# Folding the address matrix into the route matrix beside the values, and queries and keys from high and low parts

## What was changed

The address matrix is transposed and multiplied with the three route matrices once, ahead of the first block (`fold`), so that scores come straight from the normalized tokens: no address matmul and no evacuation of it per block. The folded matrix (36 columns) stands beside the value weights (128 columns) in one matrix of 164 columns, and two matmuls of two token tiles each give scores and values together, in the two preparation banks. ScalarE copies the values out and VectorE the scores, in two parts each. Queries and keys, one float32 matmul each before, become three fp32r matmuls each, from a high and a low part of the weights and of the tokens. Several small tiles move into an SBUF area that is unused at this stage, and the counts of the bank semaphores follow.

```diff
+    SV = NR * L + P
...
-    xa, C3T = spare[0:DA, 0:NTOK], spare[0:L + 1, NTOK:2 * NTOK]
-    Z = sb("Z", [P, NT * NR, L])
-    Zr = sb("Zr", [P, NT * NR, L])
+    Pw, C3T, w_sv = spare[0:DA, 0:P], spare[0:L + 1, NTOK:2 * NTOK], spare[:, 2 * NTOK:2 * NTOK + SV]
+    qk_high, qk_low = sb("qk_high", [P, 2 * P], F32R)[:, :], sb("qk_low", [P, 2 * P], F32R)[:, :]
...
             def keep_scores(b):
-                v.wait_ge(bank_full[0], 4 * b + 2)
-                v.tensor_copy(Z[:, :, :].rearrange("p a e -> p (a e)"), prep_bank[0][:, 0:NT * NR * L]).then_inc(bank_free[0], 1)
-                v.wait_ge(bank_free[0], 4 * b + 2)
+                for pair in range(2):
+                    v.wait_ge(v_kept, 2 + 2 * b + pair + 1)
+                    v.tensor_copy(Z[:, pair * 2 * NR:(pair + 1) * 2 * NR, :].rearrange("p (k r) e -> p k (r e)", k=2),
+                                  prep_bank[1 - pair][:, 0:2 * SV].rearrange("p (k c) -> p k c", k=2)[:, :, 0:NR * L]).then_inc(bank_free[1 - pair], 1)
+                for pair in range(2):
+                    v.wait_ge(bank_free[1 - pair], (4 - pair) * b + 1 + pair)
...
             moments(1, 4)
+            v.wait_ge(qk_split, 1)
+            v.tensor_tensor(qk_low, wqkv[:, 0:2 * P], qk_high.bitcast(F32), ALU.subtract).then_inc(qk_split, 1)
             low_input(0)
             keep_scores(0)
...
-            def address(b):
-                act.wait_ge(bank_full[1], 4 * b + 1)
-                act.activation(xa[:, :], prep_bank[1][0:DA, :], ACT.Copy).then_inc(bank_free[1], 1)
+            def turn_address():
+                act.wait_ge(folded, 1)
+                act.activation(Pw[:, :], prep_bank[1][0:DA, 0:P], ACT.Copy).then_inc(v_kept, 1)
+
+            def fold():
+                act.wait_ge(folded, 2)
+                act.activation(qk_high, wqkv[:, 0:2 * P], ACT.Copy).then_inc(qk_split, 1)
+                act.activation(w_sv[:, 0:NR * L], prep_bank[1][:, P:P + NR * L], ACT.Copy)
+                act.activation(w_sv[:, NR * L:SV], wqkv[:, 2 * P:3 * P], ACT.Copy).then_inc(v_kept, 1)
+
+            def values(b):
+                for pair in range(2):
+                    act.wait_ge(bank_full[1 - pair], (4 - pair) * b + 1 + pair)
+                    act.activation(tok(v_all, b, pair * 2 * P, 2 * P).rearrange("p (k d) -> p k d", k=2),
+                                   prep_bank[1 - pair][:, 0:2 * SV].rearrange("p (k c) -> p k c", k=2)[:, :, NR * L:SV], ACT.Copy).then_inc(v_kept, 1)
...
-            def values(b):
-                act.wait_ge(bank_full[0], 4 * b + 4)
-                act.activation(tok(v_all, b), prep_bank[0], ACT.Copy).then_inc(bank_free[0], 1)
...
                     evacuate_norm(b)
-                if s == 5:
-                    address(b)
+                if s == 6:
+                    values(b)
...
+            turn_address()
             norm(0)
+            fold()
             evacuate_norm(0)
-            address(0)
+            values(0)
             high_weights(0)
...
-            def address(b):
-                pe.wait_ge(xnT_ready, b + 1)
-                mm(claim(b, 1)[0:DA, :], PwT[:, :], xnT[:, :]).then_inc(bank_full[1], 1)
-
-            def scores(b):
-                pe.wait_ge(bank_free[1], 4 * b + 1)
-                o = claim(b, 2)
-                for t in range(NT):
-                    last = mm(o[:, t * NR * L:(t + 1) * NR * L], xa[:, t * P:(t + 1) * P], UT[:, :])
-                last.then_inc(bank_full[0], 1)
+            def fold():
+                pe.wait_ge(proj_loaded, 16 * NPROJ)
+                nc.tensor.transpose(prep_bank[1][0:DA, 0:P], PwT[:, :], ident[:, :]).then_inc(folded, 1)
+                pe.wait_ge(v_kept, 1)
+                mm(prep_bank[1][:, P:P + NR * L], Pw[:, :], UT[:, :]).then_inc(folded, 1)
+
+            def scores_values(b, pair):
+                if pair == 0:
+                    pe.wait_ge(xnT_ready, b + 1)
+                if b == 0 and pair == 0:
+                    pe.wait_ge(v_kept, 2)
+                o = claim(b, 1 + pair)
+                for k in range(2):
+                    t = 2 * pair + k
+                    last = mm(o[:, k * SV:(k + 1) * SV], xnT[:, t * P:(t + 1) * P], w_sv[:, :])
+                last.then_inc(bank_full[1 - pair], 1)
 
             def queries_keys(b, w):
-                mm(claim(b, 3 + w), wqkv[:, w * P:(w + 1) * P], xnT[:, :]).then_inc(bank_full[1 - w], 1)
+                if b == 0:
+                    pe.wait_ge(qk_split, 2)
+                pe.wait_ge(bank_free[0], 3 * b + 1)
+                o = claim(b, 3 + w)
+                high, low = (t[:, w * P:(w + 1) * P] for t in (qk_high, qk_low))
+                mm(o, high, x_high[:, b % 2, :], stop=False)
+                mm(o, high, x_low[:, b % 2, :], start=False, stop=False)
+                mm(o, low, x_high[:, b % 2, :], start=False).then_inc(bank_full[1 - w], 1)
...
-            def values(b):
-                o = claim(b, 6)
-                for t in range(NT):
-                    last = mm(o[:, t * P:(t + 1) * P], xnT[:, t * P:(t + 1) * P], wqkv[:, 2 * P:3 * P])
-                last.then_inc(bank_full[0], 1)
...
                 if s == 4:
-                    address(b)
-                if s == 6:
-                    scores(b)
+                    scores_values(b, 0)
+                if s == 5:
+                    scores_values(b, 1)
                 if s == 10:
                     queries_keys(b, 0)
                 if s == 12:
                     queries_keys(b, 1)
                 if s == 16:
                     transpose_weights(b)
-                if s == 18:
-                    values(b)
                 if s == 20:
                     bias(b)
 
             pe.wait_ge(ident_loaded, 16)
+            fold()
             transpose_norm(0)
-            pe.wait_ge(proj_loaded, 16 * NPROJ)
-            address(0)
-            scores(0)
+            for pair in range(2):
+                scores_values(0, pair)
             queries_keys(0, 0)
             queries_keys(0, 1)
             transpose_weights(0)
-            values(0)
```

More of the change, by code:

```diff
@@ L166, in prepare_and_mix @@
     spare = m["qs"][:, 1, :, :].bitcast(F32).rearrange("p h n -> p (h n)")
-    xa, C3T = spare[0:DA, 0:NTOK], spare[0:L + 1, NTOK:2 * NTOK]
-    Z = sb("Z", [P, NT * NR, L])
-    Zr = sb("Zr", [P, NT * NR, L])
+    Pw, C3T, w_sv = spare[0:DA, 0:P], spare[0:L + 1, NTOK:2 * NTOK], spare[:, 2 * NTOK:2 * NTOK + SV]
+    qk_high, qk_low = sb("qk_high", [P, 2 * P], F32R)[:, :], sb("qk_low", [P, 2 * P], F32R)[:, :]
+    Z = spare[:, 3 * NTOK + 0 * NT * NR * L:3 * NTOK + 1 * NT * NR * L].rearrange("p (a e) -> p a e", e=L)
+    Zr = spare[:, 3 * NTOK + 1 * NT * NR * L:3 * NTOK + 2 * NT * NR * L].rearrange("p (a e) -> p a e", e=L)
     mx = sb("mx", [P, NT * NR, 8])
-    Zd = sb("Zd", [P, NT * NR, L])
-    Ex = sb("Ex", [P, NT * NR, L])
-    Mk = sb("Mk", [P, NT * NR, L])
+    Zd = spare[:, 3 * NTOK + 2 * NT * NR * L:3 * NTOK + 3 * NT * NR * L].rearrange("p (a e) -> p a e", e=L)
+    Ex = spare[:, 3 * NTOK + 3 * NT * NR * L:3 * NTOK + 4 * NT * NR * L].rearrange("p (a e) -> p a e", e=L)
+    Mk = spare[:, 3 * NTOK + 4 * NT * NR * L:3 * NTOK + 5 * NT * NR * L].rearrange("p (a e) -> p a e", e=L)
     Sm = sb("Sm", [P, NT * NR])
@@ L196, in prepare_and_mix @@
     rstd_ready = sem("rstd_ready")
+    folded, v_kept, qk_split = sem("folded"), sem("v_kept1"), sem("qk_split")
     h_bank_t, h_bank_g, h_bank_x = h_bank[:, 0:P], h_bank[:, P:2 * P], h_bank[:, 2 * P:3 * P]
@@ L524, in evacuate_norm @@
             def evacuate_norm(b):
-                act.wait_ge(bank_full[0], 4 * b + 1)
-                ge(act, bank_full[0], 4 * (b - 1) + 4)
+                act.wait_ge(bank_full[0], 3 * b + 1)
+                ge(act, bank_full[0], 3 * (b - 1) + 3)
+                ge(act, bank_full[1], 4 * (b - 1) + 2)
                 act.activation(xnT[:, :], prep_bank[0], ACT.Copy).then_inc(xnT_ready, 1)
@@ L531, in evacuate_norm @@
                 act.activation(x_high[:, b % 2, :], prep_bank[0], ACT.Copy).then_inc(x_high_ready, 1)
-            def address(b):
-                act.wait_ge(bank_full[1], 4 * b + 1)
-                act.activation(xa[:, :], prep_bank[1][0:DA, :], ACT.Copy).then_inc(bank_free[1], 1)
+            def turn_address():
[11 more added lines that the diff above has]
+                                   prep_bank[1 - pair][:, 0:2 * SV].rearrange("p (k c) -> p k c", k=2)[:, :, NR * L:SV], ACT.Copy).then_inc(v_kept, 1)
             def high_parts(b, w):
-                act.wait_ge(bank_full[1 - w], 4 * b + (2 if w == 0 else 3))
+                act.wait_ge(bank_full[1 - w], 4 * b + 2 if w == 0 else 3 * b + 3)
                 ge(act, parts_stored, STORES * b)
@@ L579, in norm @@
                 act.wait_ge(rstd_ready, 1 + (b > 0))
-                ge(act, bank_full[0], 4 * (b - 1) + 1)
+                ge(act, bank_full[0], 3 * (b - 1) + 1)
                 for t in range(NT):
@@ L586, in middle_part @@
```

(10 more changed lines are left out.)

## What the kernel has to compute

```python
xn = _layernorm(x)
qkv = xn @ w_qkv                      # queries, keys, values: 128 x 3*128, 16 heads of 8
attn = softmax(q @ k.T * SCALE) @ v @ w_proj + b_proj
xa = xn @ P_w.T                       # address: 64 x 128
for r in 1, 2, 3:                     # three routes, 12 experts, 64 features of address
    z = xa @ U_r.T
    C_r = dense(softmax(top3(z)))     # combine weights, zero off the top three
h = gelu(sum_e C_1[:, e] * (xn @ W1[e].T))
y = sum_e C_2[:, e] * (h @ W2[e].T) + C_3 @ b2
x = x + attn + y
...
# second block: attention with positions from gates, then a mixture of 14 routed and 2 shared experts
```

## Baseline

| what | us |
|---|---|
| median of 3 runs (lowest to highest) | 1044.71 (1042.1 to 1045.55) |
| profiled execution, its own time | 1044.94 |
| its span in the trace | 1043.2 |
| TensorE matmuls busy over the span (PE) | 872.7 (84%) |
| VectorE (DVE) | 825.7 (79%) |
| ScalarE (ACT) | 675.0 (65%) |
| GpSimd (POOL) | 414.6 (40%) |

### Profiler output for the unedited kernel

The page is one execution under the profiler, slowest core; times in us unless marked ns, Lnnn a source line. Parts: engine busy times, 40 slices in busy tenths (PEclk is TensorE's granted clock), DMA queues, the critical chain, the costliest instruction groups (busy, mean ns, idle before and its releaser), DMA issues. The chain is left out here.

```text
span 1043.2 us, 16740 instructions
## 1 busy us (share of the span) xinstructions
PE 872.7 (84%) x4904; PEld 482.6 (46%) x4904; DVE 825.7 (79%) x1878; ACT 675.0 (65%) x1474; POOL 414.6 (40%) x350
## 2 busy tenths in 40 slices
PE   3899999999689999999999999859897985888502
PEld 1677777775312222222222222236666874876401
DVE  5666667778779898887888898349869979987896
ACT  4787778875257777776777787847253876766220
POOL 4488787777350000000000000000277740877885
PEclk9799999999869999998999999969998998989755
DMA  4555543172162424242323330000012441543223
GB/s 153 117 117 117 115 102 84 43 159 82 32 200 67 104 60 91 61 87 66 71 59 74 68 68 2 2 19 1 11 51 80 125 115 47 115 91 73 34 27 99
DMA packets 98386, 80.57 MB, mean 77 GB/s; under 512 B 9650, under 2 KB 94720, under 8 KB 98048
## 3 DMA queue, kind: packets, MB, share of 16 engines
q1 hardware_dynamic: 87040, 71.17, 28.0%
q0 software_dynamic: 11264, 8.43, 4.6%
HBM read 46.13 MB, written 32.85 MB: 76 GB/s over the span
## 5 line engine op out<-in xcount | busy, mean ns | idle before, releaser
L938 DVE TENSOR_REDUCE mx<-banks 128x1 f32<-128x512 f32 x480 | 300.4, 683 | 45.2 <-PE banks L1058 44.0
L1017 ACT ACTIVATE probs<-banks 128x512 f32<-128x512 f32 x512 | 268.6, 601 | 99.2 <-PE banks L1058 98.1
L1058 PE MATMUL banks<-qs,ks 74*128 74x512 bf16 x512 | 160.2, 393 | 4.8 <-ACT probs L1017 4.6
L1458 POOL DMA_INDIRECT x_all<-ys,index x64 | 118.9, 1858 | 65.5 <-DMA ys<-yg 42.5
L566 ACT ACTIVATE w<-banks,C 128x128 f32<-128x128 f32 x384 | 109.6, 373 | 50.5 <-PE banks L646 46.3
L1058 PE MATMUL banks<-probs,vw 128*32 128x512 f32 x1024 | 139.6, 618 | 0.1
L908 POOL COPY vw<-v_all 128x512 f32<-128x512 f32 (+1 forms) x8 | 4.9, 611 | 273.0 <-PE banks L1058 273.0
L1058 PEld LDWEIGHTS banks<-qs,ks 74*128 74x128 bf16 x512 | 35.9, 97 | 156.4 <-ACT probs L1017 111.7
L1443 POOL DMA_INDIRECT xs<-rows,index x64 | 74.6, 1166 | 82.8 <-DVE gate_hi L1572 64.0
L334 POOL TENSOR_TENSOR w<-w 128x512 f32<-128x512 f32 x64 | 81.9, 1280 | 53.8 <-ACT w L566 45.1
L1973 PE MATMUL banks<-w,hid 128*128 (+1 forms) x616 | 81.1, 288 | 23.7 <-ACT hid L1846 23.6
(11 more groups left out here) (240 smaller groups left out, 1654.9 us busy)
## 6 DMA issues: line engine op xcount, KB each, us to landing
ks<-qk_parts SPq DMA_DIRECT2D x48, 192.0 KB
qs<-qk_parts SPq DMA_DIRECT2D x144, 64.0 KB
leading<-lead SPq DMA_DIRECT2D x64, 128.0 KB, 2.4
lead<-leading SPq DMA_DIRECT2D x32, 256.0 KB, 2.9
qk_parts<-lead SPq DMA_DIRECT2D x48, 128.0 KB, 2.4
xs<-zrow SPq DMA_DIRECT2D x10, 580.5 KB, 7.9
xg<-xs SPq DMA_DIRECT2D x22, 258.0 KB, 3.3
ys<-yg SPq DMA_DIRECT2D x22, 256.0 KB, 2.4
```

The lines of the kernel that those rows point to most:

```text
L938: v.tensor_reduce(mx[:, o, at:at + 1], s_bank[slot(S_RING, par, o, u)], AX.X, ALU.max).then_inc(s_free, 1)
L1017: act.activation(probs[:, s % 2, j, :], e_bank[slot(E_RING, par, o, s * QUAD + j)], ACT.Exp, scale=SCALE).then_inc(exp_done, 1)
L1058: return nc.tensor.matmul(out, lhsT, rhs, start=start, stop=stop)
L1458: pool.indirect_dma_start(x_all[:, i * P:(i + 1) * P], None, ys[h][:, :], bass.IndirectOffsetOnAxis(index[:, h, c, k:k + 1], 0), compute_o ...
```

## A guess before measuring

TensorE was taken to bound the stream: 2.0 us saved per block, 14 us over seven, of which 10.5 us kept, with the part ahead of the stream even, gave 1034 us, range 1027 to 1041.

## Timing with the edit

Change in run time: +0.75%.

The changed kernel takes 1052.91 us (median of 4 runs, 1052.15 to 1053.30) beside 1044.51 us for the kernel before in the same rounds: ratio 1.0075, 95% interval 1.0063 to 1.0087. It is 8.4 us slower, where 10.7 us less was forecast.

A forecast was written before the change was run, and what follows sets the result against it.

The forecast's parts named there:

- TensorE sets the pace: Where the change acts, in the first block's mixture, TensorE was taken as the limit: busy 28.46 of 30 us at full clock.
- the one wait that the prediction named: TensorE already waits now and then for the hidden layer's low part; that wait should grow, no size given.
- The sizes of TensorE's work: Per block on TensorE, old groups of 5.24 us give way to 2.9 us of new ones, 2.3 less.
- I keep 1.5 us of each 2.0: Of 2.0 us saved per block, 1.5 reach the end, as TensorE's advance meets ScalarE and GpSimd; 10.5 us in all.
- Ahead of the stream I count that as even: Before the stream starts, the address round trip goes and folding with four small copies comes; no net change.
- The way to the other side that the prediction named: ScalarE and GpSimd in-order waits set the pace; folding and bank hand-over add 0.6 us per block: 1049 us; slower, chance 0.04.

## Afterwards

### Why the prediction was wrong

**The main cause.** The change took work off TensorE, but in this stretch a loop through VectorE set the pace, and the change made that loop longer. In each block VectorE takes up the scores, finds maxima and mask, and only then adds a finished sum to x; TensorE may not transpose the next hidden tile before that add, which reads the same PSUM bank. From a hidden tile's low part to the add VectorE needed 5.52 us before and 6.70 after, and TensorE's wait for it went from 0.58 to 2.53 us, in a block in the middle of the stream. With about 2 us taken off this VectorE chain (the mask made by one comparison) and nothing off TensorE's work, the changed kernel went from 1052.91 to 1036.96 us, and such a block, at full clock in both, from 29.90 to 28.06. With the same cut the kernel before took 1038.85 us, so there the change wins 1.9 us instead of losing 8.4.

**"TensorE sets the pace" was the step that failed.** It was read from a busy time of 28.46 in 30 us. An engine can be that busy and still be let go by another one at one place in each round: the waits of 0.54 to 0.58 us for the add, block after block, were the sign: 3.3 us between 60 and 240 us, beside 5.5 for the hidden layer's low part, the one wait that the prediction named. After the change TensorE was busy 25.96 of 30 us, and a block took 30.03 us instead of 29.59.

**The sizes of TensorE's work were right.** Forecast were 2.9 us per block for the new groups; they take 2.7. TensorE's busy time in a block fell from 28.14 to 25.84 us, the 2.3 us less that was forecast. Where the groups lie mattered more. Of what was saved, 0.07 us was won ahead of the transpose of a hidden tile that falls on step 6 of the preparation, since the last scores had stood behind it and the second pair stands ahead of it; so VectorE's chain starts no earlier. Another 0.91 us was won behind the add, and 1.17 us lost between. With queries and keys put back to one float32 matmul each, the kernel took 1053.85 us: that half of the change wins nothing that shows here.

**"I keep 1.5 us of each 2.0" was the term that was mis-sized.** It should have been -0.44 us per block. Even with the mask made by one comparison in both kernels it would have been 0.73: TensorE then saves 2.04 us per block, and the wait for the hidden layer's low part grows from 0.9 to 1.8 us, the brake that the prediction named. In the changed kernel a block takes 29.90 us at full clock, and 30.01 to 30.29 where TensorE's clock was at half for 3.4 us behind the wait for the add. Most of the longer chain is one VectorE operation, the scores less their maximum: 0.31 us before in every block of the stream, 1.16 to 1.25 in the later blocks of the changed kernel. Its two inputs lie in SBUF, and it ended 0.18 us after a GpSimd add that had begun earlier (1.28 us). Two copies of the scores instead of one, with their gaps, add 0.28 us. With the subtraction formed from PSUM instead, in two parts, it took 0.37 us beside a running GpSimd add, and the kernel 1046.50 us. That the tiles were moved to another place in SBUF is not the cause: in the same place the operation took 0.31 us in the first block.

**"Ahead of the stream I count that as even" was wrong too.** Block 1's transposes came 2.10 us later. ScalarE copies the values out in order, ahead of the high parts of the expert weights, and waited 4.90 us for the second pair of tiles, which itself waited for the low part of the tokens on VectorE. From the timelines of ScalarE, GpSimd and VectorE in the changed kernel:

```profile
16.76 0.39 ACT L555 ACTIVATE v_all<-banks 128x256 f32<-128x256 f32 x1 [4.90 <-PE banks L662]
17.04 2.85 ACT L530 ACTIVATE W_high<-ks 128x1536 fp32r<-128x1536 f32 x2
```

```profile
18.60 6.96 POOL L301 TENSOR_TENSOR W_low<-ks,W_high 128x1536 fp32r<-128x1536 f32 x2 [17.28 <-ACT W_high L530]
```

```profile
22.32 3.41 DVE L405 TENSOR_TENSOR qs<-qs 128x144 f32<-128x144 f32 x1
```

GpSimd's low parts began at 18.60 instead of 14.22 us, and a VectorE operation that takes 0.30 us alone took 3.41. In the kernel before, the subtraction was the one that was held up (3.15 us). With the high parts put ahead of the values, block 1's transposes came at 33.04 us instead of 36.30; the kernel then took 1051.18 us, too near 1052.91 for the times to settle its share.

**The start of the stream was not in the sum at all.** From block 1 to block 2 it took 28.75 us instead of 25.18. ScalarE copied the first values out behind an expert bank that it waited 3.62 us for, so VectorE took up the scores 8.04 us after block 1's transposes instead of 5.95 (at 44.34 instead of 40.15 us); the subtraction took 1.25 us here too; the first hidden tile's low part came at 52.30 instead of 47.31. Part of this is TensorE's clock and not the order of the copies: it was at half until 42.8 us, in the kernel before until 37.6. With the subtraction formed from PSUM the kernel does the same from block 1's transposes up to this point, but its clock was full, ScalarE waited 2.40 us and the scores were taken up after 6.82, so about 1.2 of these 2.1 us go with the clock. That the clock was low there is not shown to be the change's doing. TensorE had been idle for 8.3 us until 27.42; with the mask by one comparison, and with the values copied out one step earlier, it was idle for 8.1 us at the same place, and the clock stayed full.

With the values copied out one step earlier the kernel took 1045.96 us, with the subtraction from PSUM 1046.50; all 20 runs of the two, from later rounds, are below the fastest of the changed kernel (1052.15). Either cure brings the kernel level with the one before, not ahead: the loop through VectorE stays, with 1.9 to 2.0 us of TensorE's wait in each block. In their traces the stretch from block 1 to block 2 fell to 25.75 and 25.06 us, but at a granted clock of 0.93 over it against 0.83; how much of that is the cures' is not shown.

The way to the other side that the prediction named, "the gain becomes idle time" and 0.6 us lost per block (1049 us), came near in size. It named ScalarE and GpSimd for it; it was VectorE's chain, with both of them deciding when its operations are held up.

What stays open: how the 3.6 us lost from block 1 to block 2 divide between the order on ScalarE, the held-up operations and the clock, since each cure's trace differs in more than one of them. The cures were not run together.

### What to carry to other kernels

Before counting matmuls away, find the wait that each round ends on: a short wait at the same place in every block, even on an engine that is busy 95% of the time, marks a loop through another engine, and work saved outside that loop turns into waiting. Cut something off the suspected chain alone, in both kernels: that told here what the change was worth and why it did not show. Before a difference between two traces is put down to an edit, compare TensorE's granted clock in the stretch. Where work is moved ahead of the operation that starts the loop, or a copy is put in an engine's order behind a wait, price the move and not only the work.

### What the runs showed of the hardware

A VectorE operation with both inputs in SBUF was held up here for as long as a GpSimd operation on SBUF operands that began first still ran, as far as GpSimd's spans, which are rough in the profile, can tell: the same 144-column subtraction took 0.31, 0.82, 1.16 and 1.25 us, ending within 0.2 us of the GpSimd add each time it was held up, and a product of the same size took 3.41 us beside GpSimd's 3.5 us operations. With one input in PSUM, two operations took 0.37 us inside a running GpSimd add.

The Trainium skill's page "SBUF — State Buffer", section "Who interferes with whom", says that a VectorE instruction with two SBUF inputs contends with a GpSimd instruction that reads SBUF, and that one with at most one SBUF input, outside the 2-port performance modes, does not. The traces here agree on both, with the numbers above.

The profile shows such a hold-up as a long operation and not as a wait, so it stands in VectorE's busy time: the minimum, median and maximum of one operation tell it, not the list of waits.

TensorE's granted clock fell to half for 3.4 us right behind four of the six waits of about 2.5 us for the add in the changed kernel (from 80, 111, 200 and 230 us), and not behind the other two (140 and 170 us). In the kernel before, where no wait between 60 and 240 us was longer than 1.0 us, it stayed full there.
